# LayerNorm moments of six token blocks: from ones-matmuls on TensorE to batch-norm statistics on VectorE

### What is the reference?

```python
xn = (x - mean(x)) / sqrt(var(x) + 1e-5)        # x: 4 x 4096 tokens x 4096
q, k, v = xn @ Wq, xn @ Wk, xn @ Wv              # 32 query heads, 8 key/value heads of 128
q, k = rope(q), rope(k)
s = (softmax(q @ k.T / sqrt(128), causal) @ v) @ Wo
g = silu(2 * sum_h(score_h * (xn @ A_h.T) @ B_h.T))   # score = 8 * softmax(xn @ Wr.T + br)
return x + s * g
```

### What was edited?

- The host hands in x a second time, `xNt`, with tokens on the partitions. For blocks 2 to 7 GpSimd's queue loads it in 16 units of 128 tokens x 1024 features, cast to bf16, into four buffers that are free at that time: two halves of `vst`, then `t2` and `ko`. Two units go ahead of the load of the transposed block, the others behind it; each waits until the unit two before it has been read.
- VectorE runs two `bn_stats` on a unit and a `bn_aggr` on four: 8 units between the keys of the block before, 8 in its value stretch. ScalarE makes 1/std of 128x4 numbers. VectorE multiplies means and 1/std into an identity matrix, and two ones-matmuls spread them over the partitions, at the 29th matmul of the fifth value group. VectorE copies both rows out of PSUM and normalises as before.
- ScalarE's squares of blocks 2 to 7 and TensorE's 64 moment matmuls for each of them go. Blocks 0 and 1 stay as they were.
- The rotated half of a key goes to the PSUM bank `Pv[1]` and no longer to `t2`. Key norms alternate between the banks `Mb` and `Qb`, and a norm matmul waits for the maximum two before it. The constant `e8b` moves into a free part of a block buffer.

```diff
+K_MOMENTS = ((), (), (0,), (1,), (2,), (3,), (4, 5), (6, 7))
+        nat = [vst[:, 0:1024], vst[:, 1024:2048], t2[:].bitcast(BF16), ko[:]]
@@ GpSimd's queue
+            def load_nat(u):
+                n, j, i = 2 + u // 16, (u % 16) // 4, u % 4
+                b = u % 2 + 2 * (u % 16 // 8)
+                if u % 16 == 0:
+                    e.wait_ge(st_v, 16 * 2 * (n - 1))
+                    e.wait_ge(dv_xn, 4 * n)
+                if u % 16 == 9:
+                    e.wait_ge(act_ksq, NKV * n)
+                    for k in range(2):
+                        e.wait_ge(st_k[k], 16 * 4 * n)
+                if u >= 2:
+                    e.wait_ge(dv_bn, 2 * (u - 1))
+                e.dma_start(out=nat[b], in_=xNt[n, j][:, i * 1024:(i + 1) * 1024]).then_inc(ld_nat[b], 16)
             for tb in range(2, NTB):
+                for u in range(16 * (tb - 2), 16 * (tb - 2) + 2):
+                    load_nat(u)
                 load_x(tb)
+                for u in range(16 * (tb - 2) + 2, 16 * (tb - 1)):
+                    load_nat(u)
@@ VectorE
+            def moments(u):
+                j, i = u // 4, u % 4
+                b = u % 2 + 2 * (u % 16 // 8)
+                e.wait_ge(ld_nat[b], 16 * (4 * (u // 16) + u % 8 // 2 + 1))
+                if i == 0 and j:
+                    e.wait_ge(dv_mv, j)
+                for h in range(2):
+                    a = 6 * (2 * i + h)
+                    e.bn_stats(bnst[:, a:a + 6], nat[b][:, h * 512:(h + 1) * 512]).then_inc(dv_bn, 1)
+                if i == 3:
+                    e.wait_ge(dv_bn, 2 * (u + 1))
+                    e.bn_aggr(mv[:, 2 * (j % 4):2 * (j % 4) + 2],
+                              bnst[:].rearrange("p (n s) -> p n s", s=6)).then_inc(dv_mv, 1)
+            def normalise(n):
+                xb = XB[n % 2]
+                m2 = mv[:].rearrange("p (j s) -> p j s", s=2)
+                eye = idb[:].unsqueeze(1).to_broadcast([128, 4, 128])
+                e.wait_ge(dv_mv, 4 * (n - 1))
+                e.wait_ge(act_ksq, NKV * n)
+                for b in range(2):
+                    e.wait_ge(st_k[b], 16 * 4 * n)
+                e.tensor_tensor(kout[0].rearrange("p (j t) -> p j t", j=4), eye,
+                                m2[:, :, 0:1].to_broadcast([128, 4, 128]), ALU.mult).then_inc(dv_dg, 1)
+                e.wait_ge(act_rstd, n + 1)
+                e.tensor_tensor(kout[1].rearrange("p (j t) -> p j t", j=4), eye,
+                                rs[:].unsqueeze(2).to_broadcast([128, 4, 128]), ALU.mult).then_inc(dv_dg, 1)
+                e.wait_ge(pe_kn, NKV * n)
+                for i, row in enumerate((m_sb, r_sb)):
+                    e.wait_ge(pe_mr, 2 * (n - 2) + i + 1)
+                    e.tensor_copy(row, Pv[i][:]).then_inc(dv_mr, 1)
...
             def kmax(i):
                 e.wait_ge(pe_kn, i + 1)
-                e.reduce_max(kn[:, i:i + 1], Mb[:], axis=AX.X).then_inc(dv_kn, 1)
+                e.reduce_max(kn[:, i:i + 1], (Mb, Qb)[i % 2][:], axis=AX.X).then_inc(dv_kn, 1)
...
-                    e.tensor_add(kout[i % 2], t1[:], t2[:]).then_inc(dv_k, 1)
+                    e.tensor_add(kout[i % 2], t1[:], Pv[1][:]).then_inc(dv_k, 1)
                     if g > 1:
                         kmax(i - 2)
+                    if 1 <= tb and tb + 1 < NTB:
+                        for u in K_MOMENTS[g]:
+                            moments(16 * (tb - 1) + u)
...
             for tb in range(NTB):
-                stats(tb)
+                if tb < 2:
+                    stats(tb)
+                else:
+                    for u in range(8, 16):
+                        moments(16 * (tb - 2) + u)
+                    normalise(tb)
                 keys(tb)
@@ ScalarE
+            def rstd_nat(n):
+                e.wait_ge(dv_mv, 4 * (n - 1))
+                e.activation(rs[:].unsqueeze(2), mv[:].rearrange("p (j s) -> p j s", s=2)[:, :, 1:2],
+                             AF.Ln, bias=EPS).then_inc(act_ln, 1)
+                e.wait_ge(act_ln, n + 1)
+                e.activation(rs[:], rs[:], AF.Exp, scale=-0.5).then_inc(act_rstd, 1)
...
+                if j == 0 and 1 <= tb and tb + 1 < NTB:
+                    e.wait_ge(dv_bn, 2 * (16 * (tb - 1) + 8))
...
                 for j in range(8):
-                    if with_stats:
-                        for c in v_stats(j)[0 if j == 0 else 2:]:
-                            square(tb + 1, c)
-                        if j < 7:
-                            for c in v_stats(j + 1)[:2]:
-                                square(tb + 1, c)
                     value(tb, j)
-                    if with_stats and j == 4:
-                        rstd(tb + 1)
+                    if tb + 1 < NTB and j == 2:
+                        rstd_nat(tb + 1)
@@ TensorE
             def knorm(i):
                 e.wait_ge(act_ksq, i + 1)
-                if i:
-                    e.wait_ge(dv_kn, i)
-                e.matmul(Mb[:], onec[:], stsq[i % 2], start=True, stop=True).then_inc(pe_kn, 1)
+                if i >= 2:
+                    e.wait_ge(dv_kn, i - 1)
+                e.matmul((Mb, Qb)[i % 2][:], onec[:], stsq[i % 2], start=True, stop=True).then_inc(pe_kn, 1)
+            def spread_stats(n):
+                e.wait_ge(dv_k, NKV * n)
+                for i in range(2):
+                    e.wait_ge(dv_dg, 2 * (n - 2) + i + 1)
+                    e.matmul(Pv[i][:], onec[:], kout[i], start=True, stop=True).then_inc(pe_mr, 1)
...
-                    if c in v_at(j) and v_at(j).index(c) < len(todo):
-                        stats(tb + 1, todo[v_at(j).index(c)])
+                    if j == 4 and c == 28 and 1 <= tb and tb + 1 < NTB:
+                        spread_stats(tb + 1)
```

More of the change, by code:

```diff
@@ L187, in build_program @@
     xTt = din("xTt", [NTB, 128, NCD * TW])
+    xNt = din("xNt", [NTB, 4, 128, D])
     xqt = din("xqt", [NSLOT, 128, NCD * TW])
@@ L267, in build_program @@
         idf = sb("idf", [128, 8], F32)
-        e8b = sb("e8b", [8, 128], BF16)
+        bnst = sb("bnst", [128, 48], F32)
+        mv = sb("mv", [128, 8], F32)
+        rs = sb("rs", [128, 4], F32)
         br_b = sb("br_b", [128, NKV], F32)
@@ L281, in build_program @@
         sct = X1[:, 15664:15728]
+        e8b = X1[0:8, 15744:15872]
+        nat = [vst[:, 0:1024], vst[:, 1024:2048], t2[:].bitcast(BF16), ko[:]]
         pS = [en(nc.psum_tensor("pSA", [128, 1024], F32)),
@@ L299, in build_program @@
         ld_wr = sem("ld_wr")
+        ld_e8 = sem("ld_e8")
+        ld_nat = [sem(f"ld_nat{i}") for i in range(4)]
+        pe_mr = sem("pe_mr")
+        dv_bn = sem("dv_bn")
+        dv_mv = sem("dv_mv")
+        dv_dg = sem("dv_dg")
+        dv_mr = sem("dv_mr")
         ld_bm = sem("ld_bm")
@@ L383, in build_program @@
             nc.const_aps.register(F32, val, cvt[:, i:i + 1])
-        NCONST = 16 * 6
+        NCONST = 16 * 5
         def fchunk(x, c):
@@ L409, in sync_prog @@
             e.dma_start(out=idf[:], in_=ident_f).then_inc(ld_const, 16)
-            e.dma_start(out=e8b[:], in_=E8).then_inc(ld_const, 16)
             e.dma_start(out=br_b[:], in_=br).then_inc(ld_const, 16)
@@ L473, in sync_prog @@
             e.wait_ge(pe_v, 8 * NTB)
+            e.dma_start(out=e8b, in_=E8).then_inc(ld_e8, 16)
             load_kv(0)
@@ new lines, in normalise @@
+            def normalise(n):
[15 more added lines that the diff above has]
+                    e.tensor_copy(row, Pv[i][:]).then_inc(dv_mr, 1)
+                for i in range(4):
+                    x4 = xb[:].rearrange("p (h c t) -> p h c t", h=2, c=NCD)[:, :, 8 * i:8 * (i + 1), :]
+                    e.wait_ge(ld_x[n % 2][i], 16 * (n // 2 + 1))
+                    if i == 0:
+                        e.wait_ge(dv_mr, 2 * (n - 1))
+                    e.tensor_tensor(x4, x4, spread(m_sb), ALU.subtract).then_inc(dv_sub, 1)
+                    e.wait_ge(dv_sub, 4 * n + i + 1)
+                    e.tensor_tensor(x4, x4, spread(r_sb), ALU.mult).then_inc(dv_xn, 1)
@@ L599, in keys @@
                     e.tensor_mul(t1[:], K, cosb).then_inc(dv_kt, 1)
-                    e.tensor_mul(t2[0:64, :], K[64:128, :], sinb[64:128, :]).then_inc(dv_kt, 1)
-                    e.tensor_mul(t2[64:128, :], K[0:64, :], sinb[0:64, :]).then_inc(dv_kt, 1)
+                    e.tensor_mul(Pv[1][0:64, :], K[64:128, :], sinb[64:128, :]).then_inc(dv_kt, 1)
+                    e.tensor_mul(Pv[1][64:128, :], K[0:64, :], sinb[0:64, :]).then_inc(dv_kt, 1)
                     e.wait_ge(dv_kt, 3 * (i + 1))
@@ L806, in values @@
             def values(tb):
-                with_stats = tb + 1 < NTB
                 for j in range(8):
-                    if with_stats:
-                        for c in v_stats(j)[0 if j == 0 else 2:]:
-                            square(tb + 1, c)
-                        if j < 7:
-                            for c in v_stats(j + 1)[:2]:
-                                square(tb + 1, c)
                     value(tb, j)
```

(12 more changed lines are left out.)

### What does the profiler show before the change?

The page is one execution under the profiler, slowest core; times in us unless marked ns, Lnnn a source line. Parts: engine busy times, 40 slices in busy tenths (PEclk is TensorE's granted clock), DMA queues, the critical chain, the costliest instruction groups (busy, mean ns, idle before and its releaser), DMA issues.

```text
span 4221.1 us, 55773 instructions; the slowest of 8 cores (4197.6 to 4221.1 us)
## 1 busy us (share of the span) xinstructions
PE 4000.0 (95%) x17802; PEld 1763.9 (42%) x18140; DVE 2229.8 (53%) x2537; ACT 1813.7 (43%) x2172; POOL 81.7 (2%) x147
## 2 busy tenths in 40 slices
PE   6899999999999999999989999999999999999999
PEld 2344444444434444444433444444443444444444
DVE  3224333243248888888885888888884111111111
ACT  2221222212037777777764777777778300000000
POOL 1000000000000000000000000000000000000000
PEclk9999999999999999999999999999999999999999
DMA  9633321333422222222241222222221554444442
GB/s 173 115 75 78 78 55 38 78 83 75 142 56 59 46 67 62 57 61 46 61 135 45 46 56 56 51 56 56 56 56 48 202 128 109 115 110 108 115 112 68
DMA packets 95495, 340.89 MB, mean 81 GB/s; under 512 B 10096, under 2 KB 28656, under 8 KB 76528
## 3 DMA queue, kind: packets, MB, share of 16 engines
q0 software_dynamic: 24688, 153.17, 21.3%
q1 hardware_dynamic: 69376, 167.36, 12.1%
q10 hardware_dynamic: 1152, 16.78, 1.2%
HBM read 406.54 MB, written 83.89 MB: 116 GB/s over the span
## 4 chain that ended last, share of the span: by engine, by line
PE 87%; DMA 4%; DVE 4%; issue 3%; ACT 2%; DVEq 0%; ACTq 0%; SPq 0%
PE qbank L1001 20%; PE pSB L1178 10%; PE pSA L1178 10%; PE pSB L964 10%; PE pv L1051 10%; PE pSA L942 7%; PE pSA L1027 5%; PE pSB L1027 5%; DMA kfs<-ko 4%; ACT R L889 2%; PE pv L921 1%; PE mbank L1089 1%; PE pv L918 1%; DVE XB L726 1%; PE pSB L1001 1%
## 5 line engine op out<-in xcount | busy, mean ns | idle before, releaser
L726 DVE TENSOR_TENSOR XB<-XB,R 128x1024 f32<-128x1024 f32 (+1 forms) x788 | 964.0, 1223 | 188.1 <-ACT R L889 148.7
L1001 PE MATMUL qbank<-R,XB 128*128 128x512 bf16 x3840 | 978.4, 381 | 8.7
L889 ACT ACTIVATE R<-pSA,negB 128x1024 bf16<-128x1024 f32 x544 | 603.0, 1108 | 213.1 <-PE pSA L1027 163.8
L889 ACT ACTIVATE R<-pSB,negB 128x1024 bf16<-128x1024 f32 x544 | 603.2, 1109 | 205.7 <-PE pSB L1027 181.2
L1051 PE MATMUL pv<-R 128*128 128x512 bf16 x2148 | 653.1, 385 | 7.9 <-DVE R L710 5.2
L1001 PEld LDWEIGHTS qbank<-R,XB 128*128 128x128 bf16 x3840 | 370.2, 98 | 490.4 <-issue 66.2
L964 PE MATMUL pSB<-R,XB 128*128 128x512 bf16 x2001 | 482.2, 384 | 3.0 <-issue 0.7
L942 PE MATMUL pSA<-XB,R 128*128 128x512 bf16 x2048 | 463.1, 386 | 17.7 <-DVE XB L584 12.2
L1178 PE MATMUL pSB<-R,XB 128*128 128x512 bf16 x2007 | 450.0, 379 | 2.2
L1178 PE MATMUL pSA<-R,XB 128*128 128x512 bf16 x2007 | 450.0, 379 | 2.2
L1027 PE MATMUL pSA<-R 128*128 128x512 bf16 x1037 | 318.8, 385 | 50.2 <-ACT R L889 36.1
(11 more groups left out here) (109 smaller groups left out, 2640.7 us busy)
## 6 DMA issues: line engine op xcount, KB each, us to landing
XB<-Wq POOLq DMA_DIRECT2D x64, 1024.0 KB, 8.1
XB<-xTt POOLq DMA_DIRECT2D x32, 1024.0 KB, 29.5
XB<-Wo POOLq DMA_DIRECT2D x32, 1024.0 KB, 8.7
XB<-xqt SPq DMA_DIRECT2D x128, 256.0 KB, 2.9
yqT<-XB SPq DMA_DIRECT2D x128, 256.0 KB, 3.3
xnd<-XB ACTq DMA_DIRECT2D x8, 2048.0 KB, 9.6
R<-xnd SPq DMA_DIRECT2D x8, 2048.0 KB, 18.0
aod<-XB SPq DMA_DIRECT2D x32, 512.0 KB, 2.9
```

The lines of the kernel that those rows point to most:

```text
L726: e.tensor_tensor(dst, src, P, ALU.add).then_inc(dv_acc, 1)
L889: e.activation(PP[k % NB], pS[k % 2][:], AF.Exp, bias=negB[seg % 2][:, 0:1], scale=ISQ).then_inc(act_e, 1)
L1001: m = e.matmul(two(dst), ring[i % 4][:, c * 128:(c + 1) * 128], fchunk(XN[sl], c), start=(c == 0), stop=(c == NCD - 1))
```

### How fast was the old version?

| | us |
|---|---|
| median of 3 runs (range) | 4251.0 (4239.0 to 4330.15) |
| the profiled execution | 4222.6 |
| its span, slowest core | 4221.1 |
| TensorE busy | 4000.0 (95%) |
| VectorE busy | 2229.8 (53%) |
| ScalarE busy | 1813.7 (43%) |

### Did it help?

Run time went down by 3.1%.

The changed kernel is faster: 0.9687 of the time before, 95% interval 0.9628 to 0.9747. Its lowest run took 4111.22 us, the profiled one 4113.42 us; the profiled execution before took 4222.6 us. In some executions the cores of one die run at a lower granted clock; the ratio leaves those out, a plain median (4217.73 us after) does not. The ratio sets 4113.42 and 4111.22 us against 4251.0 and 4239.0 us; the two profiled executions lie 109.2 us apart, which is 2.6%.

The account below looks back on a forecast made before the run. TensorE was taken to bound the key and value projection; 82 us of moment matmuls and 40 us of norm waits made 122 us off, against 12 us for late loads, giving 4140 us, 4105 to 4195 in 8 of 10 cases.

Parts of the forecast that it names:

- Moment matmuls, 82 us at 0.22 us each: Key and value projection: 64 moment matmuls leave six blocks, two come in each; 82 us off TensorE's path.
- Norm waits, 45.2 us of which 40 go: Key norms: TensorE waited 45.2 us for the previous norm's maximum; two banks were to remove 40 us.
- VectorE has room: Block 4: VectorE waits 42.7 and 29.4 us, so sixteen units of statistics, 22 us a block, fit.
- Late loads, 12 us: Late units in the keys and just-in-time units before the spreading matmuls cost about 2 us a block, 12 us in all.
- The way to a slower kernel, 284 us: Rival: VectorE sits behind late x loads twice a block, 284 us against 122 saved, near 4410 us; slower by over 2%: 0.06.
- The level, 4140: Whole kernel: predicted time 4140 us, its 110 us gain taken from the median of 4251 us.

### Why was the prediction right?

The kernel became faster by 3.1% (0.9687, interval 0.9628 to 0.9747), or by 2.6% if the profiled executions are compared; the prediction was 4140 us, 2.6% below 4251, in a range of 4105 to 4195. The direction and the mechanism held, and the sum of the savings came out as forecast. Inside the sum, one term was too large, and an effect that the forecast did not count made up for it.

**The main cause.** TensorE bounded the projection of keys and values, and the change took 372 matmuls off it, 62 in each of six blocks. With 372 matmuls of that shape put back into the changed kernel, and nothing else, the mean span of the eight cores rose by 72.9 us, from 4100.7 to 4173.6. The second cause is the wait at the key norms: giving them two banks in the kernel before, with nothing else changed, took 41.7 us off the mean span of 4210.3. The two parts add up: with the moments moved to VectorE and the single bank kept, the mean span fell by 70.2 us; the sum of the parts is 111.9 us, and the whole change gave 109.6. The traces of the eight cores close the same sum. TensorE reaches the gate, which follows the projection, 112.1 us earlier; from 40 us on it waits 22.0 us less before that (65.7 became 43.7), and its granted clock lacks 10.4 us less to full speed (26.0 became 15.5, where 1 us at 0.50 counts 0.5 us). That leaves 79.7 us for the 372 matmuls. The smaller parts of the change (the rotated half of a key in PSUM, the constant in another place) were not run alone; the sum leaves them about nothing.

**Moment matmuls, 82 us at 0.22 us each.** Right. With the token-major loads cut to a single one, 32 key matmuls and a norm follow each other every 7.12 us, 0.216 us each, so 372 are 80 us:

```profile
457.23 0.38 PE L997 MATMUL qbank<-stq,onec 128*128 128x512 bf16 x1
457.44 7.07 PE L1018 MATMUL pSA<-XB,R 128*128 128x512 bf16 x32
464.35 0.38 PE L997 MATMUL mbank<-stq,onec 128*128 128x512 bf16 x1
```

The Trainium skill, "TensorE: Matmul & The Clock Gate", section "Wait — 56ns, not 53.3ns?", gives 215.7 ns from one matmul of 512 columns to the next at the higher clock, and the trace agrees.

**Norm waits, 45.2 us of which 40 go.** Right in the total, and partly by luck. The forecast held that a norm matmul with two banks finds the maximum that it needs long done, and so it did; but it then waits for the square of the key on ScalarE, which a second bank can't hasten. On the mean of the eight cores the norm waits fell from 42.7 us by 33.6 us with two banks alone in the kernel before, and by 28.3 us, to 14.4, in the changed kernel. Two banks alone gained 41.7 us all the same, because the lower clock that had followed most of these waits went as well: what the granted clock lacked to full speed fell from 26.0 to 17.0 us. The forecast had no term for the clock, and that it is about as large as the waits that stayed is luck.

**VectorE has room.** Right: two statistics instructions on a unit took 1.29 us against the 1.36 that were taken from the maximum, and the 16 units fit beside keys that left it idle.

**Late loads, 12 us.** Right in size. With the token-major loads cut to a single one, the gate starts 11.7 us earlier on the mean of the eight cores, and the mean span is 11.7 us shorter, about 2 us a block. The place was partly as forecast: 3.8 us of waiting before the spreading matmuls (6.9 on the slowest core), and on that core 5.7 us for key evictions behind a late unit.

**The way to a slower kernel, 284 us.** The forecast's strongest rival had VectorE sit behind loads of x twice a block for 23.7 us. It came on a small scale. On the slowest core, in each of the six blocks, one unit landed late, behind the load of x. The slowest of these took 22.8 us from issue to landing and landed 1.3 us after the last piece of x. VectorE had other keys and maxima to work on first and stood still for the late unit for 5.8 to 10.4 us. TensorE had two banks for the keys and waited 0 to 3.5 us for the eviction that followed.

**The level, 4140.** The 28 us between 4140 and 4112 come from the start of the sum, not from its terms. The forecast took its 110 us from the median of 4251. The profiled execution before had 4222.6 us, and 4222.6 - 110 = 4113 is what the changed kernel took (4111.22 and 4113.42).

### What carries over to other kernels?

Where one engine is at 95% and its work in a stretch can be counted, a count times the pace of one instruction predicts a move of that work to an idle engine, and the new waits are a small correction as long as the idle engine's time and the loads fit in the stretch. Look for the short waits in the old profile too: a wait until one's own last result had been read out of a single bank was worth, with the lower clock behind it, over a third of this gain, and a second bank was all it took. When a step is fed by two buffers, compare its pace with half of one buffer's round, landing and reading, and not with its own duration: here loads that land in 4.1 to 4.8 us and 1.29 us of reading make 2.7 to 3.0 us for a unit, and a unit came every 3.0 us.

### What did the runs show of the hardware?

Some of TensorE's short waits cost more than themselves. Granted clock in the kernel before, in stretches behind norm waits of three blocks (the columns are us, PE busy and instructions, PEclk, DMA share, GB/s):

```profile
539.00:543.00 4.00, 3.84 (x11) 0.65 0.33 98
672.23:676.00 3.77, 3.55 (x12) 0.65 0.41 100
805.00:809.00 4.00, 3.95 (x18) 1.00 0.33 98
```

The waits in front of these stretches were 2.70, 2.69 and 2.69 us long. After two of them the clock fell; after the third it did not. In the changed kernel the same happened behind the 1.70 us before the spreading matmuls, and not behind the shorter waits there in the other blocks, two of which are shown last (1.70, then 0.57 and 1.01 us):

```profile
524.00:526.50 2.50, 2.28 (x7) 0.50 0.14 44
```

```profile
639.00:643.00 4.00, 3.51 (x15) 1.00 0.39 133
758.50:762.50 4.00, 3.68 (x16) 1.00 0.39 131
```

The length of the wait alone does not decide it: waits of 1.67, 1.72 and 1.83 us at key norms in the kernel before, which ended at 639.4, 772.3 and 374.2 us, were followed by 1.00.

0.50 is the lower of the two levels, 1.2 GHz. From the first spreading matmul at 521.82 us to the next keys at 545.69 it took 23.87 us, and in the run without late loads, with a clock of 1.00, 21.80 us (407.58 to 429.38): 2.07 us more, of which 0.38 us lies between the two spreading matmuls (0.60 us apart, against 0.22) and about 1.7 us is the slower clock. So here the lower clock doubled the price of a wait of 1.70 us.

A load of 256 KB that GpSimd issues, with a cast from f32 to bf16, landed after 4.1 to 4.9 us (the medians of the three kinds of buffer in the block that was shown; single loads took 3.8 to 22.8 us). The Trainium skill, "DMA: Bandwidth & Descriptors", section "Anatomy of one DMA — SWDGE (gpsimd) path", fits 2.0 us plus the bytes over 436 GB/s; an estimate by that page is 2.6 us for the bytes written and 3.2 us for the bytes read. No run here shows what the difference is; the measured time decides.
